# Loading and the relation table in one stage, the table's products in stacked half-float parts, the edge search from every 1024th edge

**Trace summary.** How to read it: one execution, slowest core, us unless ns; L and a number is a source line. 1 busy time by engine, 2 the same in 40 slices (tenths; PEclk the granted TensorE clock), 3 DMA queues, 4 the chain that set the end, 5 groups by cost and what they waited for, 6 DMA issues and landing times. The chain is left out here.

```text
span 5364.9 us, 108843 instructions
## 1 busy us (share of the span) xinstructions
PE 4035.5 (75%) x21969; PEld 2743.9 (51%) x21969; DVE 3085.6 (58%) x8679; ACT 2305.4 (43%) x6137; POOL 3110.4 (58%) x3284
## 2 busy tenths in 40 slices
PE   7986666666666666667998588888888887888747
PEld 2333333333333333334555576677667766767723
DVE  3347777777777777763112555666666665565551
ACT  1126666666666666651100244444444444444320
POOL 0127777777777777760000377777777777777500
PEclk9995555555555555557998799999999999999978
DMA  3341121112111211125763333333333333333234
GB/s 135 158 161 45 44 50 44 44 44 50 44 44 44 50 44 44 44 62 210 279 271 127 93 105 104 104 105 105 104 105 105 104 104 105 104 105 104 70 141 166
DMA packets 403202, 533.05 MB, mean 99 GB/s; under 512 B 90860, under 2 KB 312460, under 8 KB 396716
## 3 DMA queue, kind: packets, MB, share of 16 engines
q1 hardware_dynamic: 297948, 369.90, 19.8%
q0 software_dynamic: 105168, 162.05, 13.6%
HBM read 432.81 MB, written 98.81 MB: 99 GB/s over the span
## 5 line engine op out<-in xcount | busy, mean ns | idle before, releaser
L1100 POOL DMA_INDIRECT store<-p_table,store x1612 | 1539.9, 955 | 1118.7 <-ACT store L1059 628.1
L576 POOL DMA_INDIRECT store<-rel_table,store x1612 | 1521.4, 944 | 572.8 <-issue 490.8
L600 PE MATMUL ps<-store 128*65 128x128 f32 x3224 | 1071.5, 441 | 540.6 <-DMA store<-rel_table,store 308.3
L1131 PE MATMUL ps<-arena,ident 128*128 128x128 f32 x3224 | 781.3, 326 | 372.6 <-DVE arena L1171 344.0
L600 PEld LDWEIGHTS ps<-store 128*65 128x65 f32 x3224 | 488.6, 212 | 944.4 <-DVE arena L650 671.3
L1072 ACT ACTIVATE arena<-ps 128x128 f32<-128x128 f32 x1612 | 447.6, 278 | 1112.8 <-PE ps L1134 1013.8
L1180 DVE TENSOR_TENSOR arena<-arena,ps 128x128 f32 x1612 | 464.3, 288 | 663.6 <-PE ps L1141 352.9
L1131 PEld LDWEIGHTS ps<-arena,ident 128*128 128x128 f32 x3224 | 525.0, 204 | 597.6 <-DVE arena L1171 558.1
L542 ACT CAST arena<-ps 128x392 fp8e4<-128x392 f32 x784 | 801.6, 1022 | 0.0
L650 DVE TENSOR_TENSOR arena<-arena,ps 65x128 f32 x1612 | 451.9, 280 | 538.0 <-PE ps L600 461.2
L540 ACT ACTIVATE arena<-ps,less 128x392 bf16<-128x392 f32 x784 | 460.4, 587 | 622.4 <-PE ps L591 609.2
(11 more groups left out here) (158 smaller groups left out, 3173.6 us busy)
## 6 DMA issues: line engine op xcount, KB each, us to landing
arena<-counts SPq DMA_DIRECT2D x196, 784.0 KB, 7.3
arena<-q_table SPq DMA_DIRECT2D x1612, 64.0 KB
rel_table<-arena SPq DMA_DIRECT2D x49, 1024.0 KB, 3.8
counts<-arena SPq DMA_DIRECT2D x49, 784.0 KB, 3.4
store<-rel_table,store POOLq DMA_INDIRECT x1612, 2.5
store<-p_table,store POOLq DMA_INDIRECT x1612, 2.5
p_table<-arena SPq DMA_DIRECT2D x1, 3136.0 KB, 12.6
q_table<-arena SPq DMA_DIRECT2D x1, 3136.0 KB, 14.2
```

Of the source, the lines that this page charges most:

```text
L576: pool.indirect_dma_start(feat[:, u, 0:D], None, table, bass.IndirectOffsetOnAxis(ap=stage[:, u:u + 1], axis=0)).then_inc(landed[u], 16)
L600: nc.tensor.matmul(m.ps[0:D + 1, u % 3, 0:P], feat[:, u, :], onehot[:, u, :], start=True, stop=True).then_inc(summed, 1)
L1100: pool.indirect_dma_start(m.feat[:, u, :], None, table, bass.IndirectOffsetOnAxis(ap=m.stage[:, u:u + 1], axis=0)).then_inc(landed[u], 16)
L1131: nc.tensor.matmul(m.ps[:, 4 + u % 2, 0:HID], m.ident[:], act_in[:, u % 2, :], start=True, stop=False)
```

**Timings so far.**

| what | us |
|---|---|
| time, median of 3 runs (5365.69 to 5373.88) | 5366.65 |
| the profiled execution: its own time / its span | 5366.68 / 5364.9 |
| first table product starts | 44.13 |
| last two evictions of the table start | 379.04 |
| first gather of the edge pass starts | 385.60 |
| busy in the whole span: PE / DVE / ACT / POOL | 4035.5 / 3085.6 / 2305.4 / 3110.4 |

**Reference program.**

```python
gathered = feat[src]
seg = dst.astype(jnp.int32) * R + etypes.astype(jnp.int32)      # R = 32
per_node_rel = jax.ops.segment_sum(gathered, seg, num_segments=N * R)
out = jnp.einsum('nri,rio->no', per_node_rel.reshape(N, R, D_in), weight)
...
x = _layernorm(x + _L0_gnn_ref(x, L0_gnn_weight, src, dst, edge_type_32, L0_gnn_E_per_rel), axis=-1)
```

**Modification.** The two stages become one, `front`. The inputs `x`, `w0` and `xT` are loaded at its head, `w0` and `xT` on 128 partitions (each twice). Both are scaled by a bound from their sums of squares and split: the weights into a high and a low half-float part, both on all 128 rows; `xT` with its high part on rows 0 to 63 and the low part on rows 64 to 127. Each bank of 512 columns is then two half-float products of 128 rows, one per part of the weights, summed in PSUM. A block is done in two units of 1024 columns; ScalarE evicts two units of three and VectorE the third, both with the factor that undoes the scales, and each unit is stored by itself (512 KB) from one of six buffers. The tile firsts come from the host by a broadcast load in place of products with ones. The search begins at every 1024th edge: 25 counts over 202 columns, a gather of 64 grain firsts in place of 8, and then the edge rows as before. Later stages share semaphores in place of having their own.

```diff
+SUPER = 64
+SUPERS = (NGRAIN + SUPER - 1) // SUPER
+MOST16 = 30000.0
...
+def front(nc, m, a, table):
+    half = R * D // 2
+    units = 2 * NB
+    ring = 6
...
+    pieces = [(0, 13), (13, 25), (25, 37), (37, 49)]
+    by_act = [u % 3 != 2 for u in range(units)]
...
         @block.sync
         def _(sp):
+            sp.dma_start(supers_i, a["super_firsts"].partition_broadcast(P)).then_inc(supers_landed, 16)
+            for rows in (slice(0, D), slice(D, P)):
+                sp.dma_start(wf[rows, :], a["w0"]).then_inc(w_landed, 16)
+            sp.dma_start(x_rows.rearrange("p (b d) -> p b d", d=D), a["x"].rearrange("(b p) d -> p b d", p=P)).then_inc(x_landed, 16)
+            for rows in (slice(0, D), slice(D, P)):
+                sp.dma_start(xf[rows, :], a["xT"]).then_inc(xT_landed, 16)
+            for to, name in ((m.dst, "dst"), (m.src, "src"), (m.rel, "rel")):
+                sp.dma_start(to[:], a[name]).then_inc(edges_landed, 16)
+            sp.dma_start(firsts, a["tile_firsts"].partition_broadcast(P)).then_inc(edges_landed, 16)
...
+            for u in range(units):
+                sp.wait_ge(act_copied if by_act[u] else dve_copied, copies_before(u) + 1)
+                b, h = u // 2, u % 2
+                sp.dma_start(t[b * P:(b + 1) * P, h * half:(h + 1) * half], y[:, u % ring, :]).then_inc(stored[u % ring], 16)
...
+        @block.tensor
+        def _(pe):
+            pe.wait_ge(squared, 2)
+            pe.wait_ge(ones_made, 1)
+            nc.tensor.matmul(m.ps[:, 7, 0:2], ones_d[:], squares[:], start=True, stop=True).then_inc(spread, 1)
+            pe.wait_ge(w_low, 1)
+            for u in range(units):
+                b, h = u // 2, u % 2
+                pe.wait_ge(x_low, piece_of(b) + 1)
+                if u >= 4:
+                    pe.wait_ge(act_copied if by_act[u - 4] else dve_copied, copies_before(u - 4) + 1)
...
+                for q in range(2):
+                    for k in range(2):
+                        last = nc.tensor.matmul(m.ps[:, 2 * (u % 4) + q, :], x_parts[:, b * P:(b + 1) * P],
+                                                w_parts[:, k, h * half + q * BANK:h * half + (q + 1) * BANK],
+                                                start=k == 0, stop=k == 1)
+                last.then_inc(multiplied, 1)
...
+            act.wait_ge(w_landed, 32)
+            act.activation(w_parts[:, 1, :], wf, ACT.Square, accum_out=squares[:, 0:1]).then_inc(squared, 1)
+            act.wait_ge(x_landed, 16)
+            act.activation(x_parts[:, 0:NB * D], x_rows, ACT.Square, accum_out=squares[:, 1:2]).then_inc(squared, 1)
+            act.wait_ge(rooted, 1)
+            act.activation(squares[:], scale[:], ACT.Sqrt).then_inc(rooted, 1)
+            act.wait_ge(scaled, 1)
+            act.activation(w_parts[:, 0, :], wf, ACT.Copy, scale=scale[:, 0:1]).then_inc(w_high, 1)
+            act.wait_ge(xT_landed, 32)
+            high(0)
+            act.wait_ge(loaded, total)
...
+            for u in range(units):
+                if u in (4, 10, 16):
+                    high(u // 6 + 1)
+                if by_act[u]:
+                    act.wait_ge(multiplied, u + 1)
+                    if u >= ring:
+                        act.wait_ge(stored[u % ring], 16 * (u // ring))
+                    act.activation(y[:, u % ring, :], sums_of(u), ACT.Copy, scale=unscale[:]).then_inc(act_copied, 1)
...
+            find_supers()
+            find_scales()
+            dve.wait_ge(w_high, 1)
+            dve.scalar_tensor_tensor(w_parts[:, 1, :], wf, scale[:, 0:1], w_parts[:, 0, :], op0=ALU.mult, op1=ALU.subtract
+                                     ).then_inc(w_low, 1)
+            low(0)
+            chores = {22: bound, 5: lambda: low(1), 11: lambda: low(2), 17: lambda: low(3), 20: localize, 23: relate, 26: gates,
+                      35: find_grains, 65: lambda: split_rows(0), 68: lambda: split_rows(1), 71: lambda: split_rows(2),
+                      74: lambda: split_rows(3), 77: lambda: split_rows(4), 80: gather_wide}
+            for u in range(units):
...
-        load(nc, m, a)
-
-        relation_table(nc, m, a["w0"], a["xT"], rel_table, a["grain_firsts"], a["grain_rows"])
+        front(nc, m, a, rel_table)
         first_pass(nc, m, rel_table, counts)
```

More of the change, by code:

```diff
@@ L141, in alloc @@
     m.pair_lo_rows = free_h[:, 0:PG * P // 2].bitcast(BF16).rearrange("p (g e) -> p g e", g=PG)
-    m.firsts_passed = free_h[:, PG * P // 2:PG * P // 2 + ET // 2].bitcast(BF16)
-    m.pair_hi = m.acc[:, R * D:R * D + PG * P].bitcast(I32).rearrange("p (g e) -> p g e", g=PG)
-    m.firsts = m.rows.rearrange("p b d -> p (b d)")[:, 2 * R * D:2 * R * D + ET]
+    m.x_parts = store[:, 0:NP // 2].bitcast(F16)
+    m.pair_hi = store[:, NP // 2:NP // 2 + PG * P].bitcast(I32).rearrange("p (g e) -> p g e", g=PG)
+    m.scrap_at = at - 3 * NB * D + PG * 2 * P
     m.ring = m.arena[:, NP + P:NP + P + 3 * NP].bitcast(F8).rearrange("p (k t n) -> p k t n", k=3, t=PER)
@@ L183, in sem @@
         return ctx.enter_context(nc.semaphore(name))
+    m.firsts_landed, m.rows_landed = sem("firsts_landed"), [sem(f"rows_landed{k}") for k in range(PG // 5)]
     m.always = edge_semaphores(sem, "", RING0)
@@ L201, in alloc @@
     m.multiplied = sem("multiplied")
-    m.norm_step, m.norm_stored, m.norm_steps = sem("norm_step"), sem("norm_stored"), 0
+    m.step, m.steps = sem("step"), 0
+    m.stored, m.stores = [sem(f"stored{k}") for k in range(6)], [0] * 6
+    m.loaded, m.loads = sem("loaded"), 0
     m.copied = [sem("dve_copied"), sem("act_copied")]
@@ L205, in alloc, with piece_of, sb, sem @@
     return m
[L208 to L218, removed]
+def front(nc, m, a, table):
+    half = R * D // 2
+    units = 2 * NB
+    ring = 6
+    y = m.rows.rearrange("p b d -> p (b d)")[:, 0:ring * half].rearrange("p (k c) -> p k c", k=ring)
+    wf = m.acc[:, 0:R * D]
+    w_parts = m.acc[:, R * D:2 * R * D].bitcast(F16).rearrange("p (k c) -> p k c", k=2)
+    xf = m.xT_any
+    x_parts = m.x_parts
+    x_rows = m.h.rearrange("p b d -> p (b d)")
+    at = 2 * R * D
+    supers_i = m.acc[:, at:at + SUPERS].bitcast(I32)
+    supers = m.acc[:, at + SUPERS:at + 2 * SUPERS]
+    firsts = m.acc[:, at + 2 * SUPERS:at + 2 * SUPERS + ET].bitcast(I32)
+    passed = m.acc[:, at + 2 * SUPERS + ET:at + 2 * SUPERS + ET + SUPERS // 2].bitcast(BF16)
+    scrap = m.arena[:, m.scrap_at:m.scrap_at + 1408]
+    size_w, size_b = scrap[0:D, 0:3 * D].rearrange("p (l d) -> p l d", l=3), scrap[:, 192:384].rearrange("p (l d) -> p l d", l=3)
+    bhh = scrap[:, 384:576]
+    ones_d = scrap[:, 576:576 + P]
+    firsts_of = m.pair_rows.rearrange("p g k e -> p (g k e)")[:, 0:PG * SUPER].rearrange("p (g e) -> p g e", g=PG)
+    earlier = m.pair_hi.bitcast(F32).rearrange("p g e -> p (g e)")[:, 0:PG * SUPER].rearrange("p (g e) -> p g e", g=PG)
+    pieces = [(0, 13), (13, 25), (25, 37), (37, 49)]
+    by_act = [u % 3 != 2 for u in range(units)]
+    act_before = [sum(by_act[0:u]) for u in range(units + 1)]
+    def piece_of(b):
+        return [k for k, (lo, hi) in enumerate(pieces) if lo <= b < hi][0]
+    with ExitStack() as ctx:
+        def sb(name, shape, dt=F32):
+            return ctx.enter_context(nc.sbuf_tensor(name, shape, dt))
+        def sem(name):
+            return ctx.enter_context(nc.semaphore(name))
+        squares, scale, unscale = sb("squares", [P, 2]), sb("scale", [P, 2]), sb("unscale", [P, 1])
+        supers_before, super_, super_i = sb("supers_before", [P, PG]), sb("super", [P, PG]), sb("super_i", [P, PG], I32)
+        grain, grain_i = sb("grain", [P, PG]), sb("grain_i", [P, PG], I32)
+        wide = sb("wide", [P, PG])
+        supers_landed, w_landed, x_landed, xT_landed = sem("supers_landed"), sem("w_landed"), sem("x_landed"), sem("xT_landed")
+        edges_landed, loaded = sem("edges_landed"), m.loaded
+        iotas, ident_zero = sem("iotas"), sem("ident_zero")
+        ones_made, squared, spread, rooted, scaled = sem("ones_made"), sem("squared"), sem("spread"), sem("rooted"), sem("scaled")
+        w_high, w_low, x_high, x_low = sem("w_high"), sem("w_low"), sem("x_high"), sem("x_low")
+        sized, summed_size, bounded = sem("sized"), sem("summed_size"), sem("bounded")
+        multiplied, act_copied, dve_copied = sem("rel_multiplied"), sem("rel_act_copied"), sem("rel_dve_copied")
+        stored = m.stored
+        m.stores = [16 * ((units + ring - 1 - k) // ring) for k in range(ring)]
+        step, tile_found, grain_found = m.step, sem("super_found"), sem("grain_found")
+        firsts_landed, rows_landed = m.firsts_landed, m.rows_landed
+        block = ctx.enter_context(nc.Block())
+        t = table.rearrange("(n r) d -> n (r d)", r=R)
+        row_bias = [(m.bout, "bout"), (m.bh, "bh"), (m.b2, "b2"), (m.b3, "b3"), (m.wc, "wc"), (m.b1, "b1")]
+        plain = [(m.w1[:], "w1"), (m.ww[0:D, 0:3, :], "w1"), (m.ww[D:P, 0:3, :], "w1"), (m.ww[0:D, 3, :], "w3"),
```

(222 more changed lines are left out.)

99 lines of the change are left out of this document (38 added, 61 removed).

**Effect.** Change in run time: -3.6%.

The changed kernel takes 5175.88 us (median of 4, 5174.35 to 5178.96) against 5370.26 us (median of 4, 5365.69 to 5375.86): a ratio of 0.9638, 95% interval 0.9622 to 0.9655, 194.4 us less.

What follows compares the result with a forecast made beforehand. Stores were to bound the table stage: 27 us start, 127 stores, 12 searches, 10 remaining loads give 176 us, or 194 at half clock; end near 190 in place of 384, 194 saved, so 5173 us, between 5150 and 5205.

Steps and rivals of the forecast that it cites:

- The new limit: Table stage: stores become the limit, 2.6 us of all DMA engines per block, 127 us for 49 blocks.
- TensorE's time: Table products: eight half-float products a block, 1.7 us a block, 3.4 if the granted clock falls to 0.50.
- Its step to 0.21: Table products: float matmul of 0.854 us taken as two passes of 0.43; half-float product estimated at one 0.21 us pass.
- The end at 194 us: Table stage at half clock: TensorE alone gives 27 + 167 = 194 us.
- the evictions: Table stage: evictions by units, 66 on ScalarE and 32 on VectorE, need at most 70 us in all.
- The start: Head of the stage: x lands near 12 us; scales, high and low parts take to about 27 us.
- The sum: Merged stage: 174 us of DMA work; start, stores, searches and remaining loads give 176 us; end expected near 190.
- the loads: Stage's loads: 21 us of DMA work before, some 35 us with 4.5 MB more.
- The stores' 127 us: Table stores: 0.38 DMA share over 6.84 us, 2.6 us per block, 127 us for 49 blocks.
- The edge pass: Edge pass behind the table stage: goes at GpSimd's 1.24 us a tile and stays.
- The longer search: Search in the merged stage: about 12 us of DMA work; named with the stores as possibly serializing VectorE.
- a way to end over 384 us: Strongest way to end slower: search or stores serialize VectorE, first edge pass loses warm start, 5390 us; slower 0.02.

**Why the time came out as predicted, though the start did not.**

**Main cause.** The table's stage was bound by TensorE's float products, 1.71 us each and 6.83 a block, with DMA 41% busy. Two half-float products on 128 rows do the work of one float product in 0.52 us, 2.1 us a block, and the stage becomes bound by DMA, mostly the stores of the 51 MB table. With the float products put back alone, everything else of the change kept, the kernel took 5363.1 us, 0.15% (0.05 to 0.24%) under the kernel before; with the whole change it takes 5175.9 us. In the traces that is 186.8 of the 193.7 us by which the edge pass starts earlier. Half-float products without the rest, in the old two stages, were not run, so how much they would bring by themselves is open.

**The new limit.** The prediction said that the stores would become the limit, at 2.6 us a block. Right: with one half-float product in place of each two the edge pass started at 191.4 us, against 191.9, and with each 512 KB piece of the table stored twice it started 122.8 us later, 2.5 us a block at 418 GB/s. The Trainium skill, DMA: Bandwidth & Descriptors, section Where 436 GB/s comes from, gives a ceiling of 435 GB/s for a core's 16 DMA engines at the on-chip memory's side; the 400 to 420 GB/s of this stage, with one core running, come close to it. The same section says that between HBM and SBUF the HBM side binds at about 358 GB/s, the 716 GB/s of a stack over its two cores; the stores here, with one core running, went above that.

**TensorE's time.** The prediction put a half-float product at 0.21 us, 1.7 us a block at full clock and 3.4 at half. Measured 0.26 and 2.1, as an average over stretches with a granted clock of 0.83 to 1.00. Its step to 0.21 does not follow from what it says of float: it took 0.854 us for two passes of 0.43, and one such pass would make 3.4 us a block, more than the stores' 2.6, so TensorE would have stayed the limit. The estimate came out near, and the forecast of the new limit rested on it. The end at 194 us, which the prediction derived from half clock throughout, never applied: TensorE was busy 102 of the 142 us from its first product to the last. For the evictions it gave at most 70 us in all; they took 72.8 us on ScalarE and 41.0 on VectorE, side by side, and 70 fits ScalarE's alone.

**The start.** The step that was mis-sized: x was put at 12 us and the first product at 27. x was used at 18.0 us, xT at 33.8, and the first product came at 37.6; each xT load took some 20.7 us to land, issued behind x and the weights while DMA was full, and the first stores left at 50.7 us, after ScalarE had waited for the small loads. It cost little, since DMA carried the other loads meanwhile. With the table's own loads held back until all others had landed, the first product came 17.4 us later and the edge pass only 8.9.

**The sum.** The prediction counted 174 us of DMA work, 35 of it for loads, added up 176 us for the end of the stage, had the 194 us of half clock beside it, and took 190. By the windows of the trace DMA is busy for 38.6 us in the first 40 and for about 185 us up to the end of the stage at 190.9 us (each window's share times its length). The mis-sized term is the loads: up to the first store at 50.7 us they took 44 us of DMA work, where 35 were counted, so the 4.7 MB that were added cost 23 us and not 14. Why they cost so much was not tried; x comes in pieces of 256 bytes. The stores' 127 us agree with the 122.8 us that storing the table once more took. So the stage ended at 190.9 us, and not near 176, for another reason than the half clock that the forecast of 190 leaned on, and the closeness of the end and of the kernel's time, 5175.9 us for 5173, is in part luck.

**What stayed as forecast.** The edge pass kept its pace, 129 gathers in 160 us before and after. The longer search reads (25 gathers of 64 firsts each, landing in 7.1 us where 8 firsts took 2.7) held nothing up: the last of them was issued at 50 us, the last read of edge rows at 129, and the edge pass started 7.6 us after the last eviction ended (184.3 us), most of which is the landing of the last stores.

**What was overlooked.** The prediction took the search for DMA work, and for VectorE only as a way to end over 384 us. But splitting the found rows into keys kept VectorE 99% busy from 141 to 165 us, its evictions came only every 4.8 us, TensorE waited for them up to 2.0 us at a time, and DMA fell to a share of 0.83 to 0.86 from 155 to 170 us. By these shares that is some 2.3 us of DMA time, an estimate. The search's smaller counts, 10.6 us of VectorE for 47.0, show no gain where the products are float again, as VectorE is then far from the limit; whether the old counts would have fitted into the shorter stage, where it isn't, was not tried.

**What to carry to other kernels.**

Read for the stage, not for the kernel, which engine is never idle and what share the next one has: a DMA share of 0.41 beside a full TensorE says that the stage can't shrink below about 0.41 of its length while the same bytes move, whatever is done to the products. Here it went from some 340 to 153 us, 0.45, in part as loads moved into it. Once every byte is paid for, a later first product costs only the time in which DMA stands idle, so order the loads by who needs them first and look at the DMA share of the first windows. Look as well for the stretch where a side task fills an engine that also evicts: spread thinner, it would not hold the stores up (not tried here). Half-float parts stacked on the idle half of the rows cost two products, together under a third of the time of the float product that they replace; the squares, scales and splits took some 23 us of ScalarE and VectorE as well, most of it while DMA, the stage's new limit, was busy anyway.

**What the runs showed of the hardware beyond that.**

In the table's stage the granted clock was lower where TensorE waited more. With one half-float product a bank it was 0.54 to 0.67 from 60 to 180 us; with two, 0.83 to 1.00; with two and every piece stored twice, 0.53 to 0.66 from 60 to 310 us; with float products, never idle, 1.00. An average between 0.50 and 1.00 is a mixture of 1.2 and 2.4 GHz. The Trainium skill, TensorE: Matmul & The Clock Gate, section What's actually happening, says that activity releases the throttle; these four runs agree.

The clock also shows in the 8 us that the profiled execution after gives back near its end. The same 98 matmuls behind the edge network took 11.12 us in the execution before:

```profile
5061.80 11.12 PE L1220 MATMUL ps<-w,arena 128*128 128x64 f32 x98 [0.75 <-PEq L1031]
```

and 19.49 us after:

```profile
4865.49 19.49 PE L1286 MATMUL ps<-w,arena 128*128 128x64 f32 x98 [0.75 <-PEq L1097]
...
4892.75 13.70 PE L1286 MATMUL ps<-ident,arena 128*128 128x128 f32 x98 [7.77 <-PEq L1434]
```

These matmuls did not change, and the engine came out of the same edge work both times. The mean clock of the stretch of 44.5 us that begins with the last gather was 0.88 before and 0.65 after. In the group after, the clock was 0.50 from 4870 to 4885 us although TensorE was busy 14.98 of those 15 us, so here activity alone did not bring it up, and the rule quoted above does not tell the two executions apart.

Why the clock was high in one and low in the other isn't settled. The four other profiled kernels, all variants of the changed one, take long for this group too (19.2, 19.9, 21.1 and 21.1 us), and of the kernel before there is one trace, so the traces can't exclude that the change has a part in it. The times speak for chance: 17 executions of the kernel before fall into eight of 5362 to 5369 us and nine of 5372 to 5377, and its trace belongs to the first. Single executions of one kernel can thus lie some 8 us apart; that this group of matmuls is the reason each time is not shown.
